# The experts' weights load after the first batch's exps, and the second batch in another order

**Profiler page.** How to read it: one execution, slowest core, us unless ns; L and a number is a source line. 1 busy time by engine, 2 the same in 40 slices (tenths; PEclk the granted TensorE clock), 3 DMA queues, 4 the chain that set the end, 5 groups by cost and what they waited for, 6 DMA issues and landing times.

```text
span 105.8 us, 3012 instructions; the slowest of 8 cores (102.3 to 105.8 us)
## 1 busy us (share of the span) xinstructions
PE 93.6 (88%) x1316; PEld 74.8 (71%) x1316; DVE 62.6 (59%) x211; ACT 30.2 (29%) x66; POOL 6.2 (6%) x14
## 2 busy tenths in 40 slices
PE   7699999995299998999694999989999999999990
PEld 2159776563287966967443888979999978998870
DVE  0305579620010567759998096794999999963001
ACT  0420202578022031580747822415622110000000
POOL 7700200000000002000000000300000000000000
PEclk9999999999967999999999999999999999999999
DMA  2999999996000000000000000000000000001001
GB/s 73 216 283 285 344 313 304 315 351 198 5 6 0 0 3 6 0 6 0 6 0 3 6 0 0 0 0 6 0 3 6 0 0 0 0 6 49 0 0 50
DMA packets 5037, 7.53 MB, mean 71 GB/s; under 512 B 480, under 2 KB 3904, under 8 KB 4768
## 3 DMA queue, kind: packets, MB, share of 16 engines
q1 hardware_dynamic: 4304, 6.55, 19.9%
q10 hardware_dynamic: 720, 0.79, 3.0%
HBM read 7.08 MB, written 0.26 MB: 69 GB/s over the span
## 4 chain that ended last, share of the span: by engine, by line
PE 75%; DVE 10%; issue 5%; DMA 4%; ACT 3%; POOL 1%; SPq 0%; DVEq 0%
PE banks L706 30%; PE banks L1013 13%; PE banks L986 12%; PE banks L1004 5%; DMA small<-small_in 4%; PE banks L952 4%; PE banks L759 3%; DVE top_i L556 2%; PE banks L933 2%; PE banks L968 2%; DVE top_s L547 2%; PE banks L916 1%; DVE hots L619 1%; ACT probs L372 1%; PE banks L923 1%
## 5 line engine op out<-in xcount | busy, mean ns | idle before, releaser
L986 PE MATMUL banks<-xn_t,down_sb 128*128 128x128 f32 x128 | 15.5, 276 | 0.0
L986 PEld LDWEIGHTS banks<-xn_t,down_sb 128*128 128x128 f32 x128 | 14.8, 192 | 0.2
L1013 PE MATMUL banks<-up_sb,hs 128*128 128x256 f32 x64 | 14.6, 383 | 0.0
L1013 PEld LDWEIGHTS banks<-up_sb,hs 128*128 128x128 f32 x64 | 11.9, 190 | 1.8 <-DVE hs L641 0.2
L706 PE MATMUL banks<-probs,v_near 128*32 128x128 f32 x128 | 6.3, 310 | 4.9 <-issue 3.1
L372 ACT ACTIVATE probs<-banks 128x512 f32<-128x512 f32 x16 | 8.5, 599 | 5.0 <-PE banks L706 4.9
L759 PE MATMUL banks<-const-bfloat16-1.0 128*128 128x512 bf16 x24 | 8.6, 506 | 0.8 <-PEq L1182 0.8
L706 PEld LDWEIGHTS banks<-probs,v_near 128*32 128x32 f32 x128 | 4.3, 124 | 5.9 <-issue 5.7
L408 ACT ACTIVATE hs<-banks 128x512 f32<-128x512 f32 x8 | 4.8, 603 | 12.5 <-PE banks L986 12.5
L487 DVE TENSOR_TENSOR q_op<-banks,small 128x512 f32<-128x512 f32 x4 | 2.7, 689 | 9.4 <-PE banks L706 9.4
L706 PE MATMUL banks<-q_op,k_op 32*32 32x128 f32 (+1 forms) x224 | 7.0, 280 | 1.2 <-DVE m_neg L496 1.0
(11 more groups left out here) (104 smaller groups left out, 151.4 us busy)
## 6 DMA issues: line engine op xcount, KB each, us to landing
down_sb<-down_t SPq DMA_DIRECT2D x1, 2048.0 KB, 13.4
up_sb<-up SPq DMA_DIRECT2D x1, 2048.0 KB, 20.3
fwq_sb<-fwq SPq DMA_DIRECT2D x1, 512.0 KB, 7.1
ctx_sb<-ctx_t ACTq DMA_DIRECT2D x2, 128.0 KB, 4.7
x_in<-x SPq DMA_DIRECT2D x2, 128.0 KB, 4.7
wq_sb<-wq ACTq DMA_DIRECT2D x1, 256.0 KB, 4.7
wq_sb<-wq SPq DMA_DIRECT2D x1, 256.0 KB, 6.0
wo_sb<-wo SPq DMA_DIRECT2D x1, 256.0 KB, 6.5
```

Of the source, the lines that this page charges most:

```text
L986: last = nc.tensor.matmul(banks[:, 4 + c % 2, i * T:(i + 1) * T], down_sb[:, k, a * NK:(a + 1) * NK], xn2_t[b][:, k, :], start=(k == 0), s ...
L1013: last = nc.tensor.matmul(up_ps[b][:, 0:HID], hs[b][:, a, :], up_sb[:, a, :], start=(a == 0), stop=(a == NI1 - 1))
```

**Timings so far.**

| what | value |
|---|---|
| time, median of 3 | 108.56 us (107.64 to 109.39) |
| time of the profiled execution | 107.61 us |
| its span, slowest core (core 6) | 105.8 us |
| spans of the 8 cores | 102.3 to 105.8 us |
| TensorE busy | 93.6 us (88%) |
| VectorE busy | 62.6 us (59%) |
| ScalarE busy | 30.2 us (29%) |
| bytes moved | 7.53 MB |

**Reference program.**

```python
# attention: 32 heads of 8, 8 key heads, masks of 64 and 32 tokens back
q = heads(concat([ctx, layernorm(x)]) @ Wq)
k, v = heads(layernorm(x) @ Wk), heads(layernorm(x) @ Wv)      # and ctx @ Wsk, ctx @ Wsv
wei = softmax(where(mask, q @ kcat.T / sqrt(8) + alibi, -inf))
x = x + tanh(g0) * (merge(wei @ vcat) @ Wo)
# experts: 4 heads pick 8 of 2048
q1, q2 = split(layernorm(x) @ Wfq)
s1, i1 = top_k(q1 @ keys1.T, 8); s2, i2 = top_k(q2 @ keys2.T, 8)
final, at = top_k(s1[:, None] + s2[None, :], 8)
hidden = silu(layernorm(x) @ e_down[picked].T) * relu(final)
out = x + tanh(g1) * (hidden @ e_up[picked])
```

**Change tried.** On the sync engine the loads of `down_sb` and `up_sb` wait until all eight exps of the first batch are done. In the first batch's end, one projection of the second batch's queries moves behind `times_v(0, 1)` and `outputs(0, 0)`. In the second batch the third pair's first scores (`max_alone(1, 2)`) run ahead of `query(0)` and their maxima ahead of the first batch's top-k, the values' projection moves behind `near_rest(1, 1)`, all exps run ahead of the copy of the first sums, two warm-up matmuls are dropped, and pieces of `hidden` and of VectorE's normalising are placed elsewhere. Banks are dealt out anew for it.

```diff
--- before.py
+++ after.py
@@ -180,11 +180,11 @@
         xn_ps = [banks[:, 0, 0:KC * T], banks[:, 3, KC * T:2 * KC * T]]
         q_ps = [[banks[:, 2, 0:T], banks[:, 3, 0:T]], [banks[:, 3, 0:T], banks[:, 5, 0:T]]]
         k_ps = [[banks[:, 5, 0:KALL], banks[:, 4, 0:KALL]], [banks[:, 4, 0:KALL], banks[:, 4, KALL:2 * KALL]]]
-        v_ps = [banks[:, 3, 0:NBLK * NKV * D], banks[:, 5, 0:NBLK * NKV * D]]
+        v_ps = [banks[:, 3, 0:NBLK * NKV * D], banks[:, 4, 0:NBLK * NKV * D]]
         max_at = [[0, 2, 6, 4], [0, 6, 4, 0]]
-        near_bank = [[0, 6, 0, 4], [6, 2, 6, 4]]
-        less_ps = [[banks[:, 2, :], banks[:, 2, :]], [banks[:, 3, :], banks[:, 0, :]]]
-        v_sum_ps = [[banks[:, 6, :], banks[:, 2, :]], [banks[:, 1, :], banks[:, 0, :]]]
+        near_bank = [[0, 6, 0, 4], [6, 2, 6, 0]]
+        less_ps = [[banks[:, 2, :], banks[:, 2, :]], [banks[:, 3, :], banks[:, 5, :]]]
+        v_sum_ps = [[banks[:, 6, :], banks[:, 2, :]], [banks[:, 4, :], banks[:, 5, :]]]
         out_ps = [[banks[:, 0, :], banks[:, 1, :]], [banks[:, 2, :], banks[:, 3, :]]]
         x_ps = [banks[:, 7, :], banks[:, 1, :]]
         att_ps = [banks[:, 2, :], banks[:, 6, :]]
@@ -305,6 +305,7 @@
             load(iotas[:, :], c_iota[:, :], iota_loaded)
             load(fwq_sb[:, :, :], fwq.rearrange("(k p) n -> p k n", p=128), fwq_loaded)
             load(keys_sb[:, :, :], keys_t[:, :, :], keys_loaded)
+            sp.wait_ge(near_exp, NKV)
             load(down_sb[:, :, :], down_t.rearrange("(k p) n -> p k n", p=128), down_loaded)
             load(up_sb[:, :, :], up.rearrange("(a p) n -> p a n", p=128), up_loaded)
             for b in range(B):
@@ -429,19 +430,18 @@
             k_copy(1, 0)
             k_copy(1, 1)
             xn2_copy(0)
-            v_copy(1)
             fq_copy(0)
             sims_copy(0)
             less_copy(1, 0)
             near_exps(1, (0, 1, 2, 3))
+            v_copy(1)
             less_copy(1, 1)
-            near_exps(1, (4, 5))
+            near_exps(1, (4, 5, 6, 7))
             o_copy(1, 0)
-            near_exps(1, (6, 7))
+            o_copy(1, 1)
 
             act.wait_ge(pool_cleared, 1)
             nc.scalar.activation(silu_table[:, :], half_neg[:, :], ACT.Silu)
-            o_copy(1, 1)
             silus(0, (0,))
             o_t_copy(1)
             silus(0, (1, 2))
@@ -618,18 +618,21 @@
                 for half, qs in enumerate(halves):
                     v.tensor_tensor(hot1[b][:, qs], numbers(iota1, 4 * NI1), paired(ib[:, 0, :], half, 4 * NI1),
                                     ALU.is_equal).then_inc(hot1_made, 1)
-                if b == 0:
-                    att_normalise(1, 1)
                 for half, qs in enumerate(halves):
-                    v.tensor_tensor(hot2[b][:, qs], numbers(iota2, NK), paired(ib[:, 1, :], half, NK), ALU.is_equal)
+                    if b or half == 0:
+                        v.tensor_tensor(hot2[b][:, qs], numbers(iota2, NK), paired(ib[:, 1, :], half, NK), ALU.is_equal)
+                    if b == 0 and half == 0:
+                        att_normalise(1, 0)
+                        att_normalise(1, 1)
                     dve.wait_ge(hot1_made, 2 * b + half + 1)
+                    if b == 0 and half == 1:
+                        att_residual(1)
+                        ffn_stats(1)
                     for part in range(3):
-                        if b == 0 and (half, part) == (0, 1):
-                            att_residual(1)
-                            ffn_stats(1)
-                        if b == 0 and (half, part) == (0, 2):
+                        last = weighed(v, b, half, part)
+                        if b == 0 and (half, part) == (1, 0):
                             ffn_norm(1)
-                        last = weighed(v, b, half, part)
+                            v.tensor_tensor(hot2[b][:, qs], numbers(iota2, NK), paired(ib[:, 1, :], half, NK), ALU.is_equal)
                     last.then_inc(hots_ready, 1)
 
             def activations(b):
@@ -676,15 +679,14 @@
             maxima(1, 0)
             maxima(1, 1)
             max_parts(1, 0)
+            maxima(1, 2)
             best = top_halves(0)
             pairs = top_pairs(0, best)
-            maxima(1, 2)
             maxima(1, 3)
             max_parts(1, 1)
             ranks_of = top_best(*pairs)
             names = top_names(0, *ranks_of)
             top_places(0, *names)
-            att_normalise(1, 0)
             one_hots(0)
             best = top_halves(1)
             pairs = top_pairs(1, best)
@@ -743,7 +745,7 @@
                 if b == 0:
                     pe.wait_ge(wv_loaded, 16)
                 else:
-                    pe.wait_ge(q_ready[1], NC)
+                    pe.wait_ge(max_taken, NPAIR + 3)
                 for blk in range(NBLK):
                     for k in range(KC):
                         for i in range(NSRC):
@@ -780,8 +782,6 @@
                 elif (b, p) == (1, 1):
                     pe.wait_ge(o_t_low, 1)
                     pe.wait_ge(o_t_high, 1)
-                elif (b, p) == (1, 2):
-                    pe.wait_ge(v_ready, B)
                 elif (b, p) == (1, 3):
                     pe.wait_ge(max_taken, NPAIR + 1)
                 for h in range(2):
@@ -806,6 +806,11 @@
                     max_window(b, 2 * c, n)
                     max_window(b, 2 * c + 1, n)
 
+            def max_alone(b, p):
+                max_mask(b, p)
+                for n in range(NBLK):
+                    max_window(b, p, n)
+
             def less_rows(b, c):
 
                 if (b, c) == (0, 0):
@@ -817,7 +822,7 @@
                 elif (b, c) == (1, 0):
                     pe.wait_ge(sims_ready, 1)
                 else:
-                    pe.wait_ge(max_taken, NPAIR * B)
+                    pe.wait_ge(max_taken, NPAIR + 3)
                 mm(less_ps[b][c], less_base[:, :], bident[:, :].unsqueeze(1).broadcast_to([128, NBLK, 128]), start=True, stop=False)
                 pe.wait_ge(max_split, NC * b + c + 1)
                 for n in range(NBLK):
@@ -851,7 +856,7 @@
                 elif (b, p) == (1, 2):
                     pe.wait_ge(near_exp, NKV + 2)
                 else:
-                    pe.wait_ge(max_taken, NPAIR + 3)
+                    pe.wait_ge(max_taken, NPAIR * B)
 
             def near_window(b, p, n):
                 for row, keys, m, at, _ in pieces(n):
@@ -892,8 +897,6 @@
                     pe.wait_ge(v_ready, b + 1)
                 if s == 1:
                     pe.wait_ge(less_ready, NC)
-                elif s == 2:
-                    pe.wait_ge(max_taken, NPAIR * B)
                 elif s == 3:
                     pe.wait_ge(less_ready, NC * B)
                 pe.wait_ge(near_exp, NG4 * (s + 1))
@@ -1034,9 +1037,9 @@
             near_rest(0, 2)
             near_rest(0, 3)
             times_v(0, 0)
-            project_q(1, (0,))
             times_v(0, 1)
             outputs(0, 0)
+            project_q(1, (0,))
             outputs(0, 1)
             project_q(1, (1,))
             project_k(1, 0)
@@ -1046,17 +1049,17 @@
             keep_warm(2, banks[:, 1, :])
             max_both(1, 0)
             transpose_xn2(0)
-            project_v(1)
+            max_alone(1, 2)
             query(0)
             sub_keys(0)
             less_rows(1, 0)
-            max_both(1, 1)
+            max_alone(1, 3)
             near_windows(1, 0, 1)
             near_rest(1, 0)
             near_rest(1, 1)
+            project_v(1)
             near_windows(1, 2, 3)
             less_rows(1, 1)
-            keep_warm(2, banks[:, 1, :])
             near_rest(1, 2)
             near_rest(1, 3)
             times_v(1, 0)
@@ -1065,14 +1068,14 @@
             hidden(0, 0, (0, 1))
             outputs(1, 1)
             hidden(0, 0, (2, 3))
-            hidden(0, 1, (0,))
+            hidden(0, 1)
             transpose_o(1)
-            hidden(0, 1, (1, 2))
+            hidden(0, 2, (0, 1))
             project_o(1)
-            hidden(0, 1, (3,))
-            hidden(0, 2)
-            hidden(0, 3)
+            hidden(0, 2, (2, 3))
+            hidden(0, 3, (0, 1))
             transpose_xn2(1)
+            hidden(0, 3, (2, 3))
             query(1)
             sub_keys(1)
             hidden(1, 0)
```

**Outcome.** Faster: a run takes 5.3% less time than it did.

| | before | after |
|---|---|---|
| median, beside each other | 108.28 us (4 runs, 107.64 to 109.39) | 103.25 us (4 runs, 101.70 to 113.48) |
| ratio, 95% interval | | 0.947 (0.930 to 0.964) |
| profiled execution, time | 107.61 us | 103.56 us |
| its spans, 8 cores | 102.3 to 105.8 us | 99.0 to 101.8 us |
| cores with a mean clock under 0.99 | 5 | 1 |

The change makes the kernel faster by about 5%. The ratio goes by the undisturbed executions alone: it leaves out that of 113.48 us, in which two cores of one die had a clock of 0.83, and that of 103.56 us, which is the profiled one and lies 1.8% above the fastest.

A forecast was written before the change was run, and what follows sets the result against it. TensorE's path on the slowest core was taken to bound the time, through its first-batch stop and second-batch exps wait: 5.1 and 1.2 us, sum 6.3, of which 5.2 taken, giving 103.3 us, between 101.0 and 106.0.

The forecast's parts named there:

- The stop is late instructions behind the load: First batch's products with v, slowest core: TensorE's 3.15 us stop is instructions arriving late behind 4 MB of expert weights.
- the memory traffic at 9 tenths until 26 us: Around the first batch's stop: memory traffic is at 9 tenths until 26 us and gone when TensorE resumes.
- 5.1 us less up to the second outputs transpose on the slowest core: First batch's end: with the load held back, the second outputs transpose starts at 29.3 us, not 34.4, 5.1 us less.
- the slowest core's sum: Both places on the slowest core: 6.3 us together, of which 5.2 us is taken because cores differ.
- 1.2 us for the exps ahead of the copy: Second batch: last two exps ahead of ScalarE's o_raw copy end near 57.05 us instead of 58.29, giving 1.2 us.
- No gain from the third pair's first scores ahead of the queries: Second batch: values' projection (about 1.0 us) fills the maxima wait, but these scores take 1.3 us: no gain.
- Behind 60 us TensorE is nearly full and only shifts: Kernel behind 60 us: TensorE is nearly full, so the work there only shifts in time.
- two terms that had been counted as nothing: Third pair's first scores ahead of the queries, no gain; the stretch behind 60 us, only shifts.
- The strongest way to the other side: Load at 27 to 42 us meets a later instruction fetch: 5 us lost, 108.6 us; chance of slower 0.03.
- not at 42 as forecast: Held expert weights: they land near 42 us, long before their use at 60 us.

**Why the prediction was right, and which of its terms were off.**

The forecast was 103.3 us with a range of 101.0 to 106.0; measured were 103.25 us. The main cause of the gain is the wait ahead of the load of the experts' weights: it takes away a stop of TensorE at 24 to 28 us, in which its instructions came late, together with the low clock that followed on five of the eight cores. That wait alone gives 4.3% of the 5.3%.

**The stop is late instructions behind the load: right.** With this wait alone, and no order changed, the kernel took 105.58 us against 108.88 (ratio 0.957), and the stretch from the first batch's first product with v to its expert queries fell from 16.95 us (mean of the cores) to 13.30 us on every one. With the whole new order but the load at the start, the stop was back on all cores, 1.1 to 3.2 us long, and the time 107.21 us. Sixteen matmuls put in at the start moved the stop by 16 records to the front on six cores; the other two came to the place late and did not stop. With only the second 2 MB of the weights held back, the first were in by 21 us on the slowest core and no core stopped for 0.15 us or more. The late instructions themselves are in the traces, as packets of 16 KB on a DMA queue of their own. On all 22 stops of this kind, 8 before, 8 with the new order and the load at the start, 6 with the sixteen matmuls, TensorE went on 1.3 to 1.6 us after such a packet had landed, however long the stop was. Counted in steps of 256 instructions, the packet started 3.4 to 5.4 us after TensorE had entered the block before in the kernel before, and at most 0.6 us after it with the load's wait alone. So the load in flight delays the start of the packet; where it is held no run shows, nor what fills the 1.3 to 1.6 us behind the landing.

The forecast read the memory traffic at 9 tenths until 26 us. On the slowest core the share of the DMA engines was full until 25.0 us, 0.18 from 25.5 to 26.0 us and 0.03 from 26.5 us on; the packet started at 26.14 us. The argument does not change by it.

The Trainium skill, "Runtime: NRT & Kernel Launch", section "Instruction fetch mechanics", says that instructions come in blocks of 16 KiB, 256 instructions each, over a DMA queue that the sequencer drives itself. By that rule stops should lie 256 instructions apart: the trace agrees, with 127 matmuls, 127 weight loads and 2 instructions of the sequencer from one to the next. The same section calls the cost of a new block "mostly hidden". Here the trace differs where the weights are in flight and the 256 instructions ahead take 4.2 us, with up to 3.15 us for one block; with the load held back no stop is left.

**5.1 us less up to the second outputs transpose on the slowest core: right to 0.1 us.** It lay 9.92 us behind the first product before and 4.74 us after. Two things make it up: the stop, 1.2 to 3.2 us by core (mean 2.3), and the clock, about 1.6 us on each of the five cores where it fell (mean of all 1.0). The forecast's single core had the longest stop, and the fall of the clock too. Over the eight cores 3.1 us are gained up to the first batch's expert queries. That is why only part of the slowest core's sum was to be counted, which the forecast did.

**1.2 us for the exps ahead of the copy: right, 1.34 us measured.** TensorE waited 0.45 us for them in place of 1.79. With the copy put back between the exps, it waited 1.79 us again.

**No gain from the third pair's first scores ahead of the queries: mis-sized, it is a loss of 0.57 us.** That stretch took 13.87 us with the new order and 13.30 us with the load's wait alone. Of that 0.38 us is a new wait for exps ahead of the second half of the products with v, which a projection of the second batch's queries used to cover. The next stretch, up to the second batch's products, stayed at 12.20 us in every kernel, on the cores whose clock stayed at full.

**"Behind 60 us TensorE is nearly full and only shifts": wrong by a small term, a loss of 0.40 us.** The new order leaves 16 records of expert products between the second batch's output projection and the transpose of its norm, where 36 stood before. VectorE and GpSimd need longer for the norm, and TensorE waits 1.18 us. Dealing these products out as before took the wait away and shortened the stretch from the second half of the products with v to the second batch's expert queries from 12.73 to 11.95 us (12.33 before).

Together, from the first product with v to the last residual, the mean of the cores fell from 77.3 to 73.0 us. The load's wait gives 3.8 us of it (73.5 us with it alone, on the six cores whose clock stayed at full), the new order 0.5 us: 1.3 from the exps, less 0.6 and 0.4 given back, and the rest in the last stretch. By the ratios the wait alone gives 4.3% and the whole 5.3%; their intervals overlap (0.948 to 0.966 and 0.930 to 0.964), so the order's share is taken from the stages and not from the times.

**That the time was met to 0.1 us is partly luck.** The sum was 6.3 us for the slowest core, and the forecast took 5.2 of it for the differences between cores. On that core the stretch from the first product with v to the last residual fell by 5.6 us, from 78.6 to 73.0, mostly since two terms that had been counted as nothing took 0.57 and 0.40 us back. Its span in the profiled executions fell by 4.0 us only, from 105.8 to 101.8, as it began these products 1.70 us later than before, which the forecast does not speak of.

**The strongest way to the other side came half.** The forecast's rival was that a later fetch of instructions meets the held load, TensorE stops there as long, and the time ends at 108.6 us. The held load was issued at 28 us and had landed at 45.5 us, not at 42 as forecast (its traffic was all but over at 44 us). A block of instructions was fetched in that time, and its packet was late by as much as the one before the change: it started 3.0 to 5.4 us after TensorE had entered the block ahead of it. But TensorE takes 9.1 to 9.5 us for those 256 instructions, where it takes 4.2 us for the 256 ahead of the old stop. So the packet landed 3.0 to 5.3 us before its first use, and no core's TensorE shows a wait without a releaser of 0.2 us or more there.

**What to carry to other kernels.**

A stop of TensorE without a releaser, at the same instruction on every core but of another length on each, was here instructions that came late: look for the packets of kind instruction in the trace, and whether a large load is under way, and hold back what is not needed for long. Here 4 MB that were first used at 60 us cost 1.2 to 3.2 us at 25 us, and one wait took that away. Put the load where TensorE takes long for its next 256 instructions: a packet 3 to 5 us late cost nothing where they take 9 us, and a stop where they take 4. Compare stages between start times on all cores before comparing totals of the slowest one; and when work is moved ahead on a full engine, count what is left beside the other engines' chains, since the order gained 1.3 us at one wait and gave most of it back at two others.

**What the runs showed of the hardware that was not expected.**

- The length of a stop does not say whether the clock falls behind it. Of the eight cores of the kernel before, one with a stop of 2.60 us went on at clock 1.00 and did the rest of these products in 3.53 us, and one with the same 2.60 us went on at 0.66 and took 5.13 us; one with 1.24 us kept its clock, one with 1.50 us lost it. Windows of before, core 4 and core 3, from the end of the stop:

```profile
27.72:31.20 3.48, 3.48 (x83) 3.01 (x82) 0.69 (x1) 0.59 (x1) 0.00 (x0) 1.00 0.05 16
...
27.03:32.10 5.07, 5.07 (x83) 4.34 (x82) 0.69 (x1) 0.59 (x1) 0.00 (x0) 0.66 0.01 3
```

- The same 83 records took 1.6 us more there. The two levels are 2.4 GHz, clock 1.00, and 1.2 GHz, clock 0.50. The Trainium skill, "TensorE: Matmul & The Clock Gate", section "Part 1: The HAM clock gate", says that the number of slow matmuls at the start of one and the same kernel varies from run to run. Carried over to a stop inside the kernel, that makes the clock's part of the cost chance by core; the trace agrees, since cores with the same program and the same 2.60 us stop went on at 1.00 and at 0.66.
- With the load's wait alone two cores lost clock at about 50 us without a stop ahead of it. One of them was at 0.50 from 49.5 to 56.3 us; a part of it:

```profile
51.00:54.40 3.40, 3.40 (x54) 1.94 (x56) 3.37 (x17) 1.26 (x3) 0.00 (x0) 0.50 0.01 2
```

- That fall at about 50 us is not the load's doing. In the four kernels with the old order of the second batch, the one before among them, it came on 6 of 32 cores and cost 1.1 to 2.6 us; in the four with the new order on none of 32. In the old order TensorE waits 0.97 us for VectorE's maxima there, in the new one 0.20 us and, a little later, 0.68 us for ScalarE. Whether that is the reason was not tried; if it is, the new order is worth more than the 0.5 us above.
- A core's late start goes into the time one for one: after the change core 6 began its products with v 2.67 us later than core 0 and spanned 2.7 us more. What makes a core start late was not tried.
